# A graph kernel on one core: two elementwise steps given to GpSimd, merged PSUM copies, a layer norm cut into steps, and three early loads

## The diff under test

1. POOL gets a function `logits_of(j)`: it multiplies the mask by GONE into `below` (128x64), adds the destination scores to `zr` into `am` (128x256), waits for that, and adds the two into `lg` (128x256, two buffers), signalling `lg_ready`. DVE's `logits_of` loses L1296 and L1301 and reads `lg`; the mask is now added ahead of the leaky step. In POOL's loop, `logits_of(j-2)` stands ahead of the gather of j. The third instruction waits until DVE has finished the logits of two blocks earlier.
2. The eight PSUM banks are one tensor, and ACT copies both banks of a set with one instruction of 800 elements per partition instead of two of 400.
3. The first part of the last norm is cut into steps: DVE's sums at j = 13, ACT's squares inside block 15 (after its set 7), DVE's variances at j = 16, ACT's root inside block 17, DVE's normalising at j = 19. The other two parts stay in one piece.
4. SP loads pieces 0 to 2 of layer 0 right behind the stores of block 21 (FREE), ahead of the `dup` store and the stores of the blocks that follow. They read blocks 0 to 14 of `adj` and go where `ea` lay. Pieces 3 to 5 are loaded where 0 to 5 were.

The diff, with unchanged lines and the two lines of semaphore names (`lg_step`, `lg_ready` are new) left out:

```diff
@@ -42,6 +42,8 @@
 NCH = -(-NB // 4)
...
 NPC = NB // PC
+AHEAD = 3
+FREE = NB - 4
 RING = 6
...
 CHUNKS = [UNITS[i:i + BPB] for i in range(0, len(UNITS), BPB)]
...
@@ -170,7 +172,8 @@
             Hx = [sb(f"Hx{i}", [P, 2, HP, H, HIP], F16, c) for i in range(2)]
...
             zr = sb("zr", [P, 3, U, H], F32, c)
-            am = sb("am", [P, 2, H, U], F32, c)
+            am, lg = sb("am", [P, 2, H, U], F32, c), sb("lg", [P, 2, H, U], F32, c)
+            below = sb("below", [P, U], F32, c)
...
@@ -180,7 +183,8 @@
             scale = sb("scale", [P, NB, H], F32, c)
...
 
-        bank = [ctx.enter_context(nc.psum_tensor(f"bank{i}", [P, BANK], F32)) for i in range(8)]
+        banks = ctx.enter_context(nc.psum_tensor("banks", [P, 8, BANK], F32))
+        bank = [banks[:, i, :] for i in range(8)]
 
...
             wp1 wp2 wp3 wr1 wr2 ints rec_out rowi_ready dr0 dr1 dr2 dr3 dr4 dr_used off_ready wt_ps wt_sb
...
@@ -274,6 +278,14 @@
             def store_dup(j):
...
                 sp.dma_start(lh_d[j, :, :], dup[:, j % 3, :, :, :].rearrange("p q u k -> p (q u k)")).then_inc(s[f"dup{j % 3}"], 16)
+
+            def load_piece(n):
+                c, q = n // NPC % NCH, n % NPC
+                if n >= RING:
+                    sp.wait_ge(s["pc_used"], n - RING + 1)
+                w = len(blocks_of(c)) * P
+                sp.dma_start(pieces[:, n % RING, :, 0:w], adj[q * PC:(q + 1) * PC, :, c * BANK:c * BANK + w].rearrange("j p n -> p j n"))\
+                    .then_inc(s[f"pc{n % RING}"], 16)
 
...
                 store_dup(0)
...
@@ -292,14 +304,14 @@
                             d0 = d * U + c * HP
...
                                          rows[j % 2][r0:r0 + HIP, :, :, :].rearrange("i o v n -> i (o v) n")).then_inc(s[f"adj{j % 2}"], 16)
-
-            def load_piece(n):
-                c, q = n // NPC % NCH, n % NPC
-                if n >= RING:
-                    sp.wait_ge(s["pc_used"], n - RING + 1)
-                w = len(blocks_of(c)) * P
-                sp.dma_start(pieces[:, n % RING, :, 0:w], adj[q * PC:(q + 1) * PC, :, c * BANK:c * BANK + w].rearrange("j p n -> p j n"))\
-                    .then_inc(s[f"pc{n % RING}"], 16)
+                    if j == FREE:
+
+                        sp.wait_ge(s["elog_sb"], NG)
+                        sp.wait_ge(s["eaT_ps"], NE)
+                        sp.wait_ge(s["adj0"], 64 * 8)
+                        sp.wait_ge(s["adj1"], 64 * 8)
+                        for n in range(AHEAD):
+                            load_piece(n)
 
...
                 b = h % 4
...
@@ -319,7 +331,7 @@
                 sp.wait_ge(s["adj1"], 64 * (NB // 2))
...
                     sp.wait_ge(s[f"dup{k}"], 16 * len(range(k, NB, 3)))
-                for n in range(RING):
+                for n in range(AHEAD, RING):
                     load_piece(n)
...
                 edge_tiles(sp, src_t[:, :], src, s["ld_st"])
...
@@ -477,11 +489,29 @@
                                             in_offset=bass.IndirectOffsetOnAxis(ap=off[:, j:j + 1], axis=0))\
...
 
+            def logits_of(j):
+
+                pool.wait_ge(s[f"zr{j % 3}"], 16 * (j // 3 + 1))
+                if j:
+                    pool.wait_ge(s["lg_ready"], j)
+                pool.tensor_scalar(below[:, :], negb[:, j, :], GONE, None, ALU.mult)
+                pool.tensor_tensor(am[:, 0, :, :], zr[:, j % 3, :, :].rearrange("p u h -> p h u"),
+                                   sdst[:, j, :].rearrange("p (h o) -> p h o", o=1).broadcast_to([P, H, U]), ALU.add).then_inc(s["lg_step"], 1)
+                pool.wait_ge(s["lg_step"], j + 1)
+                if j >= 2:
+                    pool.wait_ge(s["s1_sb"], j - 1)
+                pool.tensor_tensor(lg[:, j % 2, :, :], am[:, 0, :, :], below[:, :].rearrange("p (o u) -> p o u", o=1).broadcast_to([P, H, U]),
+                                   ALU.add).then_inc(s["lg_ready"], 1)
+
             def attention():
                 pool.wait_ge(s["z_out"], 16 * (NH + 1))
-                for j in range(NB):
+                for j in range(NB + 2):
+                    if j >= 2:
+                        logits_of(j - 2)
+                    if j >= NB:
+                        continue
                     if j >= 3:
-                        pool.wait_ge(s["s1_sb"], j - 2)
+                        pool.wait_ge(s["lg_step"], j - 2)
                     pool.indirect_dma_start(out=zr[:, j % 3, :, :].rearrange("p u f -> p (u f)"), out_offset=None, in_=z_d,
...
                         .then_inc(s[f"zr{j % 3}"], 16)
...
@@ -1009,8 +1039,8 @@
                 act.wait_ge(s["set_ps"], i + 1)
...
                 o = Att[j % 2][:, :, :].rearrange("p i (d q) -> p d i q", d=2)[:, :, :, p0:p0 + BPB]
-                for d in range(2):
-                    m = act.copy(o[:, d, :, :], bank[i % 3 * 2 + d][:, 0:4 * H * NB].rearrange("p (q i) -> p i q", q=4))
+                i2 = i % 3 * 2
+                m = act.copy(o, banks[:, i2:i2 + 2, 0:4 * H * NB].rearrange("p d (q i) -> p d i q", q=4))
                 m.then_inc(s["set_sb"], 1)
...
             def result_evacuated(j):
...
@@ -1019,12 +1049,14 @@
                     act.wait_ge(s["t_ps"], j)
...
 
-            def last_norm(k):
+            def squares_last(k):
                 act.wait_ge(s["less_ready"], NCH + k + 1)
...
                 act.sem_inc(s["squares"], 1)
+
+            def roots_last(k):
                 act.wait_ge(s["var_ready"], NCH + k + 1)
...
@@ -1044,9 +1076,14 @@
                             exps(j + 2)
...
                             duplicate_weights(j + 1)
-                    for k in range(3):
+                        if q == 7 and j == CUT[1] + 3:
+                            squares_last(0)
+                        if q == 7 and j == CUT[1] + 5:
+                            roots_last(0)
+                    for k in range(1, 3):
                         if j == CUT[k + 1] + 1:
-                            last_norm(k)
+                            squares_last(k)
+                            roots_last(k)
 
...
                 for q in range(EPRE, NE + 2):
...
@@ -1290,20 +1327,14 @@
 
...
                 v = j % 2
-                dve.wait_ge(s[f"zr{j % 3}"], 16 * (j // 3 + 1))
+                dve.wait_ge(s["lg_ready"], j + 1)
                 if j >= 2:
                     dve.wait_ge(s["e_sb"], j - 1)
-                dve.tensor_tensor(am[:, 0, :, :], zr[:, j % 3, :, :].rearrange("p u h -> p h u"),
-                                  sdst[:, j, :].rearrange("p (h o) -> p h o", o=1).broadcast_to([P, H, U]), ALU.add)
-                dve.drain()
-                dve.scalar_tensor_tensor(out=am[:, 1, :, :], in0=am[:, 0, :, :], scalar=0.2, in1=am[:, 0, :, :], op0=ALU.mult, op1=ALU.max)
-                dve.drain()
-                dve.scalar_tensor_tensor(out=am[:, 0, :, :], in0=negb[:, j, :].rearrange("p (o u) -> p o u", o=1).broadcast_to([P, H, U]),
-                                         scalar=GONE, in1=am[:, 1, :, :], op0=ALU.mult, op1=ALU.add)
-                dve.drain()
-                dve.tensor_reduce(mx[:, 0, :], am[:, 0, :, :], AX.X, ALU.max)
-                dve.drain()
-                dve.tensor_tensor(am2[:, v, :, :], am[:, 0, :, :],
+                dve.scalar_tensor_tensor(out=am[:, 1, :, :], in0=lg[:, v, :, :], scalar=0.2, in1=lg[:, v, :, :], op0=ALU.mult, op1=ALU.max)
+                dve.drain()
+                dve.tensor_reduce(mx[:, 0, :], am[:, 1, :, :], AX.X, ALU.max)
+                dve.drain()
+                dve.tensor_tensor(am2[:, v, :, :], am[:, 1, :, :],
                                   mx[:, 0, :].rearrange("p (h o) -> p h o", o=1).broadcast_to([P, H, U]), ALU.subtract)
...
                 dve.drain()
...
@@ -1361,14 +1392,19 @@
                                          accum_out=st[:, 0, j:j + 1])
...
 
-            def last_norm(k):
-                b0, b1 = CUT[k], CUT[k + 1]
-                less, var, std, inv = (st[:, i, b0:b1] for i in range(4))
+            def means_last(k):
+                less = st[:, 0, CUT[k]:CUT[k + 1]]
                 dve.tensor_scalar(less, less, -1.0 / D, None, ALU.mult).then_inc(s["less_ready"], 1)
+
+            def variances_last(k):
+                var = st[:, 1, CUT[k]:CUT[k + 1]]
                 dve.wait_ge(s["squares"], NCH + k + 1)
                 dve.tensor_scalar(var, var, 1.0 / D, EPS, ALU.mult, ALU.add).then_inc(s["var_ready"], 1)
+
+            def norms_last(k):
+                b0, b1 = CUT[k], CUT[k + 1]
                 dve.wait_ge(s["std_ready"], NCH + k + 1)
-                dve.reciprocal(inv, std)
+                dve.reciprocal(st[:, 3, b0:b1], st[:, 2, b0:b1])
                 dve.drain()
...
                     dve.tensor_scalar(xs[:, b, :], xs[:, b, :], st[:, 0, b:b + 1], st[:, 3, b:b + 1], ALU.add, ALU.mult)\
...
@@ -1397,9 +1433,17 @@
                         weights_of(j + 2)
...
                         weighted(2 * j + 2)
-                    for k in range(3):
```

(13 more changed lines are left out.)

## What the kernel has to compute

```python
def gcn(x):                       # three products with the weighted adjacency
    acc = cur = x
    for _ in range(3):
        cur = segment_sum(edge_weight[:, None] * cur[src], dst, N)
        acc = acc + cur
    return acc
x = layernorm(x + gcn(x))

def gat(x):                       # H = 4 heads of 32, attention over incoming edges
    h = (x @ W_node.T).reshape(N, 4, 32)
    e = (edge_attr @ W_edge.T).reshape(E, 4, 32)
    att = sum(concat[h[src], h[dst], e] * a, -1)
    att = where(att > 0, att, 0.2 * att)
    m = maximum(segment_max(att, dst), 0)
    ex = exp(att - m[dst])
    denom = segment_sum(ex, dst) + (E - deg)[:, None] * exp(-m)
    return segment_sum((ex / denom[dst])[:, :, None] * h[src], dst, N)
x = layernorm(x + gat(x))
```

## Baseline

| | before |
|---|---|
| median of 3 runs | 1551.42 us (1548.02 to 1551.43) |
| profiled execution | 1546.07 us |
| its span | 1544.3 us |
| PE busy | 1346.1 us (87%) |
| DVE busy | 976.9 us (63%) |
| ACT busy | 659.2 us (43%) |
| POOL busy | 109.1 us (7%) |
| mean granted TensorE clock | 0.954 |

### Profiler output for the unedited kernel

The page is one execution under the profiler, slowest core; times in us unless marked ns, Lnnn a source line. Parts: engine busy times, 40 slices in busy tenths (PEclk is TensorE's granted clock), DMA queues, the critical chain, the costliest instruction groups (busy, mean ns, idle before and its releaser), DMA issues.

```text
span 1544.3 us, 50235 instructions
## 1 busy us (share of the span) xinstructions
PE 1346.1 (87%) x22570; PEld 985.5 (64%) x22570; DVE 976.9 (63%) x1467; ACT 659.2 (43%) x1550; POOL 109.1 (7%) x102
## 2 busy tenths in 40 slices
PE   3969999997499999999999898956888888788896
PEld 3969999996344454444445788855666666566664
DVE  5379999999300010000011788889999998799993
ACT  3236666665100000001112000017788888788886
POOL 1622111110000000000000000011000000000000
PEclk9999999998799999999999899987999999799998
DMA  6627888866789879959892577720000000000000
GB/s 215 226 79 227 240 247 227 244 171 160 218 287 369 298 265 354 302 170 406 302 354 96 139 209 210 211 65 13 14 14 14 14 14 13 11 15 14 20 11 25
DMA packets 214642, 250.32 MB, mean 162 GB/s; under 512 B 43578, under 2 KB 146487, under 8 KB 214294
## 3 DMA queue, kind: packets, MB, share of 16 engines
q1 hardware_dynamic: 210422, 236.52, 47.3%
q0 software_dynamic: 4000, 10.54, 2.2%
HBM read 197.88 MB, written 49.14 MB: 160 GB/s over the span
## 4 chain that ended last, share of the span: by engine, by line
PE 51%; DVE 22%; DVEq 14%; DMA 6%; issue 4%; ACT 1%; SPq 1%; POOL 0%; ACTq 0%; POOLq 0%
PE bank L684 26%; PE bank L611 8%; DVE Lq L1342 7%; DVEq L1324 5%; DVEq L1298 5%; PE bank L579 4%; PE bank L721 4%; PE bank L569 3%; DMA hib<-slp 2%; DMA drow<-in_dst,rowi 2%; DVEq L1347 1%; DVE L L1161 1%; PE bank L723 1%; DVE Hx L1351 1%; PE bank L753 1%
## 5 line engine op out<-in xcount | busy, mean ns | idle before, releaser
L1013 ACT COPY Att<-bank 128x400 f32<-128x400 f32 x800 | 342.0, 514 | 91.4 <-PE bank L753 90.8
L753 PE MATMUL bank<-Hx,Lq 64*128 64x100 f16 x6400 | 222.6, 215 | 70.0 <-DVE Hx L1351 68.8
L753 PEld LDWEIGHTS bank<-Hx,Lq 64*128 64x128 f16 x6400 | 164.5, 98 | 145.5 <-DVE Hx L1351 78.8
L764 PE MATMUL bank<-Att,xa 128*32 128x128 f32 x5000 | 217.4, 291 | 0.0
L611 PE MATMUL bank<-L,Hw 128*52 128x128 bf16 x4800 | 170.9, 227 | 21.4 <-DVE Hw L1171 14.0
L1351 DVE TENSOR_TENSOR Hx<-Hq,wdup 128x3328 f16<-128x3328 f16 x100 | 184.7, 1889 | 4.1 <-issue 0.4
L895 ACT COPY rows<-bank 116x512 f32<-116x512 f32 x200 | 117.3, 587 | 120.4 <-PE bank L611 95.7
L611 PEld LDWEIGHTS bank<-L,Hw 128*52 128x52 bf16 x4800 | 147.1, 109 | 31.3 <-DVE Hw L1171 15.3
L721 PE MATMUL bank<-Tp,lob 128*128 128x100 bf16 x2418 | 151.0, 209 | 12.1 <-DVE sel L1284 8.3
L721 PEld LDWEIGHTS bank<-Tp,lob 128*128 128x128 bf16 x2418 | 146.4, 99 | 16.9 <-issue 7.7
L684 PE MATMUL bank<-pieces,xs 128*128 128x512 f32 (+1 forms) x350 | 137.9, 554 | 17.8 <-DMA pieces<-adj 17.8
(11 more groups left out here) (173 smaller groups left out, 1246.8 us busy)
## 6 DMA issues: line engine op xcount, KB each, us to landing
pieces<-adj SPq DMA_DIRECT2D x90, 1280.0 KB, 8.6
adj<-rows SPq DMA_DIRECT2D x100, 416.0 KB
lob<-slp SPq DMA_DIRECT2D x26, 992.0 KB, 6.0
ea<-in_edge_attr SPq DMA_DIRECT2D x25, 992.0 KB, 8.2
hib<-slp SPq DMA_DIRECT2D x78, 64.0 KB, 4.8
pieces<-adj SPq DMA_DIRECT2D x15, 320.0 KB, 3.1
lh_d<-dup SPq DMA_DIRECT2D x25, 64.0 KB, 4.8
lhd<-lh_d SPq DMA_DIRECT2D x25, 64.0 KB, 1.8
```

The source lines that it names most:

```text
L753: m = pe.matmul(bank[i % 3 * 2 + d][:, v * H * NB:(v + 1) * H * NB].rearrange("p (h i) -> p h i", h=H), Lq[n % 2][rows, pp, :], Hx[n % 2][ ...
L764: m = pe.matmul(bank[7][h * HD:(h + 1) * HD, 0:P], xa[:, i, h * HD:(h + 1) * HD], Att[j % 2][:, h * NB + i, :], start=(i == 0), stop=(i == ...
L1013: m = act.copy(o[:, d, :, :], bank[i % 3 * 2 + d][:, 0:4 * H * NB].rearrange("p (q i) -> p i q", q=4))
```

## Expected

DVE's instruction stream was taken to bound attention, and PE's idling the seam. The terms 5.3 - 0.7 + 0 + 7.0 + 6.0 = 17.6 us gave 1533.8 from the median 1551.42, put at 1533, range 1508 to 1553.

## Measured

Faster: a run takes 1.4% less time than it did.

| | before | after |
|---|---|---|
| median, 4 runs of each | 1551.43 us | 1530.43 us (1528.56 to 1534.11) |
| ratio | | 0.9861, 95% interval 0.9841 to 0.9881 |
| profiled execution | 1546.07 us | 1528.56 us |
| its span | 1544.3 us | 1526.7 us |
| POOL busy | 109.1 us | 205.8 us |

The change gains 21 us by the medians (18.5 to 24.7 by the interval) and 17.5 by the two profiled executions. Two executions, 2186.41 us of the kernel before and 2503.1 us of e9, were in a slow state, and the ratios leave them out.

What follows compares the result with a forecast made beforehand.

Steps and rivals of the forecast that it cites:

- the sum: Whole kernel: 5.3 - 0.7 + 0 + 7.0 + 6.0 = 17.6 us gained.
- DVE's two instructions, 27.8 us: Attention loop: two instructions leaving DVE spare 1.21 us a block, 27.8 us over 23 blocks if nothing comes back.
- The hold, 0.98 us a block: Attention loop: POOL's instructions hold DVE's for 0.37 + 0.14 + 0.47 us a block, leaving 5.3 us net.
- The period: One attention block: 19.17 us, DVE's instruction stream alone; forecast to become 18.9 us.
- The start, 0.7 us lost: Start of attention: POOL makes the first `lg` later than DVE did; 0.7 us lost, between 0 and 2.
- The norm, 7.0 us: First norm part in steps within the attention loop: 7.0 us gained, between 4 and 8.
- The merged copy, 0: ACT's copies in attention: one for two banks saves ACT 0 to 0.4 us a set, the kernel 0.
- The early pieces, 6.0 us: Seam between adjacency and layers: loading three pieces early gains 6.0 us, between 3.3 and 13.5.
- the dearer end: Seam: stores move by the whole 9.6 us, last store lands at 422.5, 3.3 us gained.
- DVE is not held: Rival, attention loop: DVE always goes first and POOL waits; 40.1 us gained, 1511 us; chance 0.25.
- long POOL instructions: Rival, attention loop: additions of 1.2 us hold DVE 2.24 us a block; 11.4 us slower, 1563 us; chance 0.14.
- both rivals on the pieces: Seam: early pieces hidden wholly, 1526 us, chance 0.13; or stores' delay dearer, seam gains nothing, 1539 us, chance 0.06.

Runs made afterwards that it cites:

- e9: The kernel of e8 with POOL waiting for DVE's weights of blocks 0 and 1 before it begins block 2's logits: 1532.09 us, ratio 0.9858.
- both POOL experiments: The changed kernel with POOL's three instructions replaced by two additions of 4 elements, 1512.87 us; and with POOL's addition of destination scores done twice, 1549.68 us.
- e4: The changed kernel with two copies of 400 elements for each set again: 1531.39 us, ratio 0.9855.
- e8: The changed kernel with the logits of blocks 0 and 1 on DVE as before, POOL's function from block 2: 1530.82 us, ratio 0.9847.
- e11: The changed kernel with the edits of e9 and ACT's twelve squares in four groups of three inside blocks 14 to 17: 1531.47 us, ratio 0.9853.

## Review

### Why the prediction was right

The forecast was 1533 us and the sum 17.6; measured 1530.43, a gain of 21.0 by the medians and 17.5 by the profiled executions. The waits that the prediction named are those that the traces show. That the sum met 17.5 almost exactly is luck: three of its terms were off and cancelled, and the executions of one kernel differ by 5 us and more. By these two traces the 17.5 us are 16.96 between the first Lq and the last, 4.58 lost at the start, 6.24 gained at the seam and 1.12 lost between seam and attention.

- *DVE's two instructions, 27.8 us.* The 1.21 us a block is right: with POOL's work cut to 4 elements the period fell by just that.
- *The hold, 0.98 us a block.* Mechanism right: POOL's `lg` holds the STT of the finish, `am` the second Hx. Measured 0.82: 0.23 at the STT, 0.55 at Hx, and 0.04 that the rows shown don't place. The prediction's 0.37, 0.14 and 0.47 had the wrong split. `lg` takes 0.73 us and not 0.57, but the STT starts 0.36 behind it instead of 0.20, and is only 0.23 longer. `below` takes 0.39 in the open and not 0.24, but it waits for the end of Lq, ends at 1253.25 and leaves the first Hx at its 1.89 us. POOL's additions are 0.70 to 0.73 us in the open, between the bounds of 0.50 and 0.85 and nearer the upper; the reason for taking 0.57, that an affine select is dearer than an addition, has nothing here that bears it out. Net 0.39 a block instead of 0.23, and the first two iterations, in which `finish` is missing, gain more (18.04 to 17.40 us), as do the last two (18.81 to 17.98, 15.35 to 14.99). In all 10.5 to 12.1 us came where 5.3 was forecast.
- *The period.* The prediction took 19.17 us, one of the few longer blocks, for the usual one, which is 18.81; its forecast of 18.9 for the new period was 0.5 over the measured 18.42, 0.36 of it for that reason. The sum doesn't use the period, so it wasn't touched.
- The row on which this rested is the gather held behind Lq; the reverse, DVE held by POOL, is now in the rows of both POOL experiments. The Trainium skill, "SBUF — State Buffer", section "Who interferes with whom", says that two-input DVE instructions and POOL instructions that read SBUF contend, and that the order of issue decides who is blocked; these runs agree: 0.54 us for one addition more. The prediction's estimate from the Trainium skill, "GPSIMD Engine Reference", section "Elementwise — side-by-side cycle accounting", some 0.7 us for the addition, agrees with 0.70 to 0.73. What it would have given back in all, nearly the whole 27.8 us, did not come true: a third was kept in the loop.
- *The start, 0.7 us lost.* Mis-sized: 4.6 us lost. The prediction counted POOL's longer way to the first `lg` but not that its next instructions, for blocks 1, 2 and 3, run close together there and hold DVE's short instructions one by one, 0.16 us becoming 0.67.
- *The norm, 7.0 us.* Mis-sized: 3.3 to 5.0. The 6.77 us wait went, but ACT's squares cost DVE 3.5 us at the finish in one trace (21.88 against 18.42) and 4.9 in the other (23.31), not 0.9. The prediction let PE run three sets ahead of ACT; twelve squares in one place are longer than that, so PE stopped for 2.16 and 4.20 us and its clock fell. Spreading them gave 3.0 to 4.6 us back.
- *The merged copy, 0.* Right, 0.3 by e4.
- *The early pieces, 6.0 us.* Right, 6.2 in these two traces and 6.7 by the means of all. ACT's first octet of block 24 was forecast for about 402 at the dearer end and came at 401.77; the last store came at 420.4 where that end had 422.5. PE took 15.11 us for pieces 3 to 5 behind its idling, where the forecast had 12.9 + 2.4.
- 1.1 us of the seam's gain was gone by the attention stage in these two executions; it is not explained, and within the spread of 6.3 us.

Of the rivals, "DVE is not held" falls with the two POOL experiments, "long POOL instructions" with the 0.7 us rows, and both rivals on the pieces with the seam's trace.

### What to carry to other kernels

An elementwise instruction given to POOL is paid for on DVE by most of its length if it holds one of DVE's two-input instructions: 0.54 us of 0.70 for an addition here, and a third of what left DVE was kept in the loop. What POOL does while DVE runs short instructions, as at the start of this stage, cost more than it spared. Work put into another engine's idle time must be cut to the size of the gaps in which it stands: twelve squares in one place cost DVE 3.5 to 4.9 us, in groups of three next to nothing.

### What the runs showed of the hardware that was not expected

DVE instructions of 4 elements, a tensor-scalar among them, took 0.59 to 0.72 us instead of 0.16 to 0.22 while POOL was adding at the start of attention. In the loop's blocks the waiting `am` got its turn between the two Hx, which stand in line back to back, and the second took 2.43 us instead of 1.89. DVE's reductions (one input) kept their 0.42 us. Three kernels (e8, e9, e11) that compute the first two logits on DVE had 0.36 us more in about every third block, without a wait that the profile shows; the kernels before and after have it in one to three blocks. Its cause stays open.
